# A graph network kernel: three orders of work changed inside a pair of graphs, and GpSimd's scale and shift cut into chunks of 128 tokens

### What is the reference?

```python
h = relu(layernorm(x))
for l in range(3):
    scores = leaky(h @ a_i[l] + (h @ a_j[l]).T + b[l]); scores[no edge] = -inf
    h1 = layernorm(h + softmax(scores) @ h) * g1[l] + beta1[l]
    ff = gelu(h1 @ W1[l] + b1[l]) @ W2[l] + b2[l]
    h  = layernorm(h1 + ff) * g2[l] + beta2[l]
x = x + h
wh = relu(layernorm(x)) @ W
e = leaky(wh @ a1 + (wh @ a2).T); e[no edge] = -9e15
out = x + leaky(softmax(e, axis=1) @ wh)
```

### Which lines change?

In step 2 (from the second pair on) TensorE makes the broadcast rows of the bounds behind the third down block and no longer ahead of it, and ScalarE takes the turned features of the projection ahead of the row of low bounds. In step 4 the last mask chunk is made ahead of the attention norm, no longer behind it. In step 5 mask chunks 1 and 2 are made between the chunks of the attention sum, no longer ahead of the input's statistics. In all steps GpSimd's layer_input makes a scale and a shift for each of four chunks (eight operations of 256 columns) where it made them for each of two halves (four operations of 512); two semaphores count four instead of two.

```diff
--- before.py
+++ after.py
@@ -186,8 +186,8 @@
         ln2_shift = sem("ln2_shift", 2)
         ln2_apply = sem("ln2_apply", 2)
         dots_done = [sem(f"dots_done{b}") for b in range(2)]
-        x_scaled = sem("x_scaled", 2)
-        x_ready = sem("x_ready", 2)
+        x_scaled = sem("x_scaled", NC)
+        x_ready = sem("x_ready", NC)
         last_scaled = sem("last_scaled", 2)
         last_ready = sem("last_ready")
 
@@ -582,9 +582,11 @@
                 early_turn = s.final is not None and not soon
                 if early_turn:
                     final_turn(s.final[0], free, n)
-                if soon or early_turn:
+                if soon:
                     bound_rows(n + 1)
                 down(n, side, layer, 2)
+                if early_turn:
+                    bound_rows(n + 1)
                 if early_turn:
                     project(s.final[0], free)
                 up(n, layer, 5)
@@ -796,8 +798,8 @@
                         high_part(n + 2)
                     early_turn = s.final is not None and s.layer_a > 0
                     if early_turn:
+                        final_h(s.final[0], free)
                         low_row(n + 1)
-                        final_h(s.final[0], free)
                     gelu(n, layer, 4)
                     if s.final is not None and s.layer_a == 0:
                         final_apply(*s.final)
@@ -957,6 +959,8 @@
                         last.then_inc(ln1_chain.sem, 1)
                     if prepare is not None and c == 0:
                         input_shift(prepare)
+                    if prepare is not None and side == 0 and c < 2:
+                        prepare_masks(prepare, 1, (c + 1,))
                     if masks is not None:
                         prepare_masks(masks[0], masks[1], (c,))
                 if graph_normed is not None:
@@ -1213,16 +1217,20 @@
                     if s.early_masks is not None:
                         prepare_masks(s.early_masks[0], s.early_masks[1], (0,))
                     if s.prepare is not None:
-                        prepare_masks(s.prepare, s.side, (2,) if s.side == 0 else (1, 2))
+                        if s.side == 0:
+                            prepare_masks(s.prepare, 0, (2,))
                         input_stats(s.prepare, s.side, pair + 1)
                     if s.ff_graph is not None:
 
                         dve.wait_ge(x_ready.sem, x_ready.at(n - 1))
                     attention_sum(n + 1, other, s.prepare, None,
                                   s.stats[0] if s.final is None and s.stats is not None else None)
+                    if s.prepare is not None and s.side == 0:
+                        prepare_masks(s.prepare, 0, (3,))
                     attention_norm(n + 1)
+                    if s.prepare is not None and s.side == 1:
+                        prepare_masks(s.prepare, 1, (3,))
                     if s.prepare is not None:
-                        prepare_masks(s.prepare, s.side, (3,))
                         layer_scores(n + 2, s.side, s.prepare, (n + 1, s.layer_a))
                     if s.early_masks is not None:
                         prepare_masks(s.early_masks[0], s.early_masks[1], (1,))
@@ -1265,18 +1273,15 @@
             def layer_input(n, side, layer):
 
 
-                for half in range(2):
-                    part = slice(2 * half, 2 * half + 2)
-                    pool.wait_ge(ln2_apply.sem, ln2_apply.at(n, half + 1))
-                    row = g2_row[:, layer:layer + 1, :].broadcast_to([P, NC // 2, D])
-                    to = x_nat[:, side, part, 0:D] if layer < LAST else normed[:, part, :]
-                    pool.tensor_tensor(to, normed[:, part, :], row, ALU.mult).then_inc(x_scaled.sem, 1)
-                    pool.wait_ge(x_scaled.sem, x_scaled.at(n, half + 1))
+                for c in range(NC):
+                    pool.wait_ge(ln2_apply.sem, ln2_apply.at(n, c // 2 + 1))
+                    to = x_nat[:, side, c, 0:D] if layer < LAST else normed[:, c, :]
+                    pool.tensor_tensor(to, normed[:, c, :], g2_row[:, layer, :], ALU.mult).then_inc(x_scaled.sem, 1)
+                    pool.wait_ge(x_scaled.sem, x_scaled.at(n, c + 1))
                     if layer < LAST:
-                        shift = beta2_row[:, layer:layer + 1, :].broadcast_to([P, NC // 2, D])
-                        pool.tensor_tensor(to, to, shift, ALU.add).then_inc(x_ready.sem, 1)
+                        pool.tensor_tensor(to, to, beta2_row[:, layer, :], ALU.add).then_inc(x_ready.sem, 1)
                     else:
-                        pool.tensor_tensor(x_res[:, side, part, :], x_res[:, side, part, :], normed[:, part, :],
+                        pool.tensor_tensor(x_res[:, side, c, :], x_res[:, side, c, :], normed[:, c, :],
                                            ALU.add).then_inc(x_ready.sem, 1)
 
             def residual_shift(pair, side):
@@ -1365,7 +1370,7 @@
             row = g2_row[:, LAST:LAYERS, :].broadcast_to([P, NC // 2, D])
             pool.tensor_tensor(normed[:, 2:4, :], normed[:, 2:4, :], row, ALU.mult).then_inc(x_scaled.sem, 1)
             pool.wait_ge(x_scaled.sem, x_scaled.at(B * LAYERS - 1, 1))
-            pool.tensor_tensor(x_res[:, 1, 2:4, :], x_res[:, 1, 2:4, :], normed[:, 2:4, :], ALU.add).then_inc(x_ready.sem, 2)
+            pool.tensor_tensor(x_res[:, 1, 2:4, :], x_res[:, 1, 2:4, :], normed[:, 2:4, :], ALU.add).then_inc(x_ready.sem, NC)
             inverse_root(lng_chain, B - 1, lng_rstd, rstd_g)
```

### Where does the old version spend its time?

How to read it: one execution, slowest core, us unless ns; L and a number is a source line. 1 busy time by engine, 2 the same in 40 slices (tenths; PEclk the granted TensorE clock), 3 DMA queues, 4 the chain that set the end, 5 groups by cost and what they waited for, 6 DMA issues and landing times.

```text
span 2032.2 us, 30833 instructions
## 1 busy us (share of the span) xinstructions
PE 1862.5 (92%) x11009; PEld 1586.9 (78%) x11009; DVE 1560.6 (77%) x4927; ACT 1252.4 (62%) x1948; POOL 881.7 (43%) x703
## 2 busy tenths in 40 slices
PE   3899999999899989999899998999989999999995
PEld 2787777888788878888778887788877888788884
DVE  6678887688777797778877689677887688777755
ACT  2566666666657565675665666756666666666562
POOL 3355453435433444343534354433453435433450
PEclk9899999999999999999999999999999999999998
DMA  4000100011000110001100011000100011000100
GB/s 166 22 32 22 63 11 22 1 42 35 8 22 1 42 43 1 22 1 48 37 1 22 13 36 37 1 22 22 53 12 21 1 42 32 11 11 1 32 1 21
DMA packets 40625, 52.33 MB, mean 26 GB/s; under 512 B 2926, under 2 KB 30872, under 8 KB 40472
## 3 DMA queue, kind: packets, MB, share of 16 engines
q1 hardware_dynamic: 40472, 50.37, 7.8%
HBM read 41.97 MB, written 8.39 MB: 25 GB/s over the span
## 4 chain that ended last, share of the span: by engine, by line
PE 44%; DVE 36%; POOL 8%; ACT 7%; issue 5%; DMA 0%; DVEq 0%; ACTq 0%; POOLq 0%
PE acc L426 12%; PE acc L493 11%; PE ps_u L465 7%; PE acc L530 5%; POOL columns L1263 5%; DVE probs L938 4%; PE acc L512 3%; DVE junk L906 3%; DVE probs L1071 2%; DVE stats L998 2%; DVE probs L1075 2%; PE ps_t L389 2%; DVE stats L852 2%; DVE normed L970 2%; DVE h_lo L977 1%
## 5 line engine op out<-in xcount | busy, mean ns | idle before, releaser
L493 PE MATMUL acc<-w_hi,gelu_hi 128*128 128x256 f32 x1536 | 463.6, 302 | 17.3 <-POOL gelu_lo L1297 17.3
L723 ACT ACTIVATE g_full<-ps_u,vec_all 128x512 f32<-128x512 f32 x384 | 259.5, 689 | 330.7 <-PE ps_u L465 164.4
L1297 POOL TENSOR_TENSOR gelu_lo<-g_full,gelu_hi 128x512 fp32r<-128x512 f32 x240 | 310.1, 1301 | 313.1 <-ACT gelu_hi L731 253.5
L493 PE MATMUL acc<-w_hi,gelu_lo 128*128 128x256 f32 x1536 | 432.6, 282 | 0.0
L493 PE MATMUL acc<-w_lo,gelu_hi 128*128 128x256 f32 x1536 | 431.9, 281 | 0.0
L426 PE MATMUL acc<-x_nat,probs 128*128 128x257 f32 x1536 | 377.7, 394 | 54.3 <-DVE normed L951 27.1
L426 PEld LDWEIGHTS acc<-x_nat,probs 128*128 128x128 f32 x1536 | 279.5, 191 | 149.8 <-ACT probs L698 43.8
L1263 POOL TENSOR_TENSOR columns<-columns 128x4 f32<-128x4 f32 x128 | 135.8, 1061 | 563.9 <-DVE columns L867 563.9
L493 PEld LDWEIGHTS acc<-w_hi,gelu_hi 128*128 128x128 f32 x1536 | 290.9, 189 | 35.2 <-POOL gelu_lo L1297 29.4
L493 PEld LDWEIGHTS acc<-w_lo,gelu_hi 128*128 128x128 f32 x1536 | 291.7, 190 | 6.1
L493 PEld LDWEIGHTS acc<-w_hi,gelu_lo 128*128 128x128 f32 x1536 | 290.3, 189 | 0.0
(11 more groups left out here) (130 smaller groups left out, 3669.3 us busy)
## 6 DMA issues: line engine op xcount, KB each, us to landing
adj_in<-adj_dram SPq DMA_DIRECT2D x64, 256.0 KB, 2.8
x_nat<-x_dram SPq DMA_DIRECT2D x16, 512.0 KB, 5.2
x_res<-x_dram SPq DMA_DIRECT2D x16, 512.0 KB, 4.1
out_dram<-x_res SPq DMA_DIRECT2D x64, 128.0 KB, 1.7
x_res<-L_gnn_W_dram SPq DMA_DIRECT2D x5, 1024.0 KB, 5.2
mask_g<-L_gnn_W_dram SPq DMA_DIRECT2D x1, 1024.0 KB, 11.7
attn_row<-L_gnn_attn_w_dram SPq DMA_DIRECT2D x1, 512.0 KB
g_row<-L_gnn_g_dram SPq DMA_DIRECT2D x1, 384.0 KB
```

The costliest lines, as they stand in the source:

```text
L493: last = pe.matmul(acc[side][c // 2][:, cols:cols + D], h[:, r, tok], w[:, layer, f, :], start=False, stop=(f == FC - 1 and i == 2), skip_ ...
L723: full = act.activation(g_full[:, f % 2, :], ps_u[f % 2][:, :], ACT.Gelu, bias=b1_col[:, layer, f:f + 1])
L1297: pool.tensor_tensor(gelu_lo[:, f % RING, :], g_full[:, f % 2, :], gelu_hi[:, f % RING, :].bitcast(F32), ALU.subtract).then_inc(lo_done[0] ...
```

### What were the times without the change?

| | before |
|---|---|
| median of three runs | 2033.32 us (2033.3 to 2037.89) |
| profiled execution, its own time | 2034.0 us |
| its span | 2032.2 us |
| TensorE matmul busy | 1862.5 us (92%) |
| VectorE busy | 1560.6 us (77%) |
| ScalarE busy | 1252.4 us (62%) |
| GpSimd busy | 881.7 us (43%) |
| chain that ended last | PE 44%, DVE 36%, POOL 8%, ACT 7%, issue 5% |

### Faster or slower?

About level: a run takes 0.41% less time than it did.

The changed kernel takes 2026.22 us in the median of 14 runs (2023.66 to 2027.33), and the kernel before, run beside it, 2035.47 us in the median of 14 (2027.83 to 2037.89). The ratio is 0.9959 with a 95% interval of 0.9951 to 0.9966: 9.3 us less, where about 21 were forecast. The time lies inside the stated range, near its slow end, but the gain is well short of the forecast one.

The account below looks back on a forecast made before the run. The prediction took a chain passing between TensorE and VectorE to bound the kernel. Its terms of 10, 7, 3.5 and about 10 us sum to 30 us, two thirds kept as 20 us: 2012 us, range 1996 to 2028.

Parts of the forecast that it names:

- the change of step 5: Step 5: two mask chunks leave the stretch ahead of the input's statistics; 0.5 us, seven times, 3.5 us gained.
- the holds by GpSimd: layer_input, 47 steps: each hold of VectorE falls from about 1.2 to 0.7 us; about 10 us gained.
- Step 2 (the bound rows behind the third down block): Step 2: the down block fills TensorE's wait, the projection follows at once; 1.4 us in seven steps, 10 us.
- Step 4 (the last mask chunk ahead of the attention norm): Step 4: the mask chunk falls into the wait for GpSimd's root; about 1 us, seven times, 7 us.
- The rival named ahead: layer_input: 256-column operations cost nearly 1 us, more VectorE operations are held, kernel takes 2042 us; chance of slower 0.08.

### Why was the prediction wrong in its size?

The forecast was a fall by 21 us, as two thirds of a sum of 30 us from four terms; measured were 9.3 us. The direction was right. What was won lies in steps 2 and 4 of a pair, which became 0.86 and 0.44 us shorter, in step 0 (0.5 us, where TensorE's clock stayed up) and in the first pair (3.5 us in the profiled executions, not followed further); steps 1 and 3 lost 0.2 us each. The main cause of the shortfall is the change of step 5: with its two mask chunks alone put back ahead of the input's statistics, the kernel took 2018.87 us in place of 2026.22. A term entered as a gain of 3.5 us was a loss of 7.35.

**The step that failed: "the first now stands ahead of the second chunk's sum; I count 0.5 us, seven times".** The forecast took the two mask chunks out of VectorE's work ahead of the input's statistics and set them between the four chunks of the attention sum. The price of that place was set too low for the first chunk, and the second, which stands ahead of the third sum, had no price at all. A chunk took 0.9 us where it stood before, with GpSimd idle. Between the sums they ran while GpSimd made its subtractions: the first took 2.9 us, two of its operations 1.24 and 1.27 us where they took 0.29 and 0.22, and the second 1.8 us. The statistics did start earlier, by 2.7 us counted from the step's start, and nothing of that was left: against the kernel before, the second sum ended 0.9 us earlier in the step, the third 1.0 us later and the last 0.3 us later. Against the kernel with the masks put back, the second sum ended at the same place, the third 1.9 us later and the last 1.2 us later. The attention norm follows the last sum, and TensorE needs the norm: where its granted clock was 1.00, TensorE waited 0.72 us for it, with the masks put back not at all, and step 5 lasted 39.6 us in place of 38.5. In the four other pairs, with a wait of 1.97 us or more for the second sum, the granted clock fell for a while to the lower of its two levels (1.2 of 2.4 GHz). In three of these step 5 lasted 40.05 us, but the step behind it was shorter by as much, so that the lower clock cost time in one pair alone. The order of work in that place costs, shown by the run with the masks put back; that the holds by GpSimd make most of the 2.9 us is read from the ends of the operations in the trace, and was not isolated by a run.

**The second step that failed: the holds by GpSimd, "fewer elsewhere: about 10 us over 47 steps".** The forecast had GpSimd's eight operations of 256 columns hold VectorE for 0.7 us each where four of 512 held it for 1.2. With this part of the change alone the kernel took 2032.62 us, 2.9 less than before. The mechanism was right, and so was the size of an operation (estimated 0.73, measured 0.74 us): in step 5, where three operations of the column chain run beside the early part of GpSimd's list, the two longest shrank from 1.15 and 1.24 to 0.60 and 0.71 us, and step 5 fell by 0.8 us; step 0 fell by 0.5. What had no price is the other side of the same estimate: eight operations last longer than four. In step 2 they lasted 5.9 us where four took 5.1, and met a second operation of a chain that used to come just behind them; step 4 shows the same. In steps 1 and 3 the first half of the list ended 0.4 us later and met the scaling of the projected features, of which two operations took 0.82 us in place of 0.62. Steps 1 to 4 grew by 0.15 to 0.44 us. By groups, the three held operations of the column chain fell only from 49.5 to 45.2 us in the whole kernel, and one of them became slower in the mean; that one before, then after:

```profile
L916 DVE TENSOR_TENSOR columns<-s_both,columns 128x4 f32<-128x4 f32 x48 | 14.7, 306 | 1.7
```

```profile
L918 DVE TENSOR_TENSOR columns<-s_both,columns 128x4 f32<-128x4 f32 x48 | 16.4, 342 | 1.6
```

With GpSimd's chunks kept only behind the last layer (steps 5 and 0), and halves in steps 1 to 4, the changed kernel took 2019.1 us in place of 2026.22: in steps 1 to 4 the chunks were a loss.

**What was right in kind.** Steps 2 and 4 gained, but less than was counted. Step 2 (the bound rows behind the third down block), "1.4 us in each of seven steps": with GpSimd's layer_input in halves, and so the three changes of order alone, the step became 1.25 us shorter, and with the chunks 0.86, since the later column chain holds the bound rows back. The down block fills TensorE's wait for the column chain (1.41 us before, 0.44 after), and the projection follows the bound rows at once. Step 4 (the last mask chunk ahead of the attention norm), "about 1 us": 0.6 us with halves and 0.44 with chunks. The mask chunk does fall into the wait for the root. But the hold that had been on it passed to the next operation of the same kind, the first dot product, 1.60 us where the next such one took 0.47 (VectorE's timeline, then GpSimd's, in the changed kernel):

```profile
965.03 0.29 DVE L879 CUSTOM_DVE_ANT_0 junk<-mask_nat,ident_b 128x128 bf16<-128x128 bf16 x1
...
967.40 1.60 DVE L896 CUSTOM_DVE_ANT_0 junk<-x_nat,attn_row,vec_all 128x256 bf16<-128x256 f32 x1
...
969.27 0.47 DVE L896 CUSTOM_DVE_ANT_0 junk<-x_nat,attn_row,vec_all 128x256 bf16<-128x256 f32 x1
```

```profile
964.80 1.06 POOL L1271 TENSOR_TENSOR columns<-columns 128x4 f32<-128x4 f32 x1 [1.11 <-DVE columns L869]
967.44 1.27 POOL L1302 TENSOR_TENSOR gelu_lo<-g_full,gelu_hi 128x512 fp32r<-128x512 f32 x1 [1.57 <-DVE normed L974]
```

The rival named ahead, GpSimd operations of nearly 1 us and a kernel of 2042 us, did not come: by groups they take 0.69 to 0.81 us in the mean.

The Trainium skill, page "SBUF — State Buffer", section "Who interferes with whom", says that a VectorE instruction with two inputs in SBUF contends with a GpSimd instruction that reads SBUF. The trace agrees: the dot product of x_nat and attn_row took 1.60 us beside GpSimd's subtraction, while in step 2 of the kernel before the dot product that reads acc, a PSUM bank, took 0.41 us wholly within a GpSimd subtraction (866.32 us, beside the operation from 866.19 to 867.47).

### What carries over to other kernels?

Work that is moved into a wait of one engine has to be priced by what the other engine does at that moment: here an operation of 0.22 us took 1.27 beside GpSimd, in front of sums that TensorE needed. It has also to be followed to the end of the chain: in the pairs whose clock stayed up, the time was not lost in the wait that stands out in the timeline (1.97 us, over at the same place in the step both ways), but in a later one, for the norm behind the last sum. Cutting a long holding operation into smaller ones helps only where the held chain runs amid them; where the chain comes just behind, the longer sum of the pieces reaches into it. A change of several parts is best read by the length of each step of the period, where gains and losses of a few tenths of a microsecond stand side by side.

### What was not expected of the hardware?

A hold passes on: in step 5 of the changed kernel, each time GpSimd started its next operation, a VectorE operation on four columns behind it waited for that one (0.60 and 0.71 us, where the same operations take 0.16 us in steps 1 and 3). GpSimd's root on four columns is an exception: while it ran (964.80 to 965.86 us) the mask operation of the changed step 4, with two operands in SBUF, took its plain 0.29 us, and so in each of the seven pairs. The Trainium skill, page "SBUF — State Buffer", section "SBUF: two separate sides", has whichever of the two starts first hold the shared pair of ports for the whole instruction; this row differs, and the measurement decides.

TensorE's granted clock, 1.00 through step 5 of the same pair before, fell to its lower level behind a single wait of 1.97 us in some pairs of the changed kernel and not in others with the same wait (step 5 lasts 40.05 us in three pairs and 39.6 in three). In the kernel before it fell in step 5 of two of seven pairs, behind a wait of 1.95 us that the others have too.
